# Moving the dense unit between the weighting and the second score group in a four-stage transformer kernel

## The chip, the cores and the metric

The kernel runs on one core of a Trainium2 chip. The metric is the device time of one execution in microseconds; lower is better. The kernel before was timed three times: median 1386.15 us, from 1383.49 to 1388.2.

## The reference

The input x is 4 sequences of 512 tokens with 512 channels, in f32. Four sublayers follow, each with a layer norm ahead and a residual sum behind:

```python
x = x + attention_0(layernorm(x))   # 32 heads of 16, qkv and output with bias, softmax over all keys
x = x + layernorm(x) @ W.T + bias   # W = scale * (code - 128), blocks of 32
x = x + attention_1(layernorm(x))   # 32 heads, rotary angles, causal mask, no bias
x = x + signs_ffn(layernorm(x))     # three layers with +1/-1 weights, relu * 2 between
```

## The kernel before, in words

Each engine runs its own program, written out by hand, and all programs follow one count of slots. Slot s is one step of attention: four heads (a quad of heads, of a pair group g and half) and one block k = s % 4 of 128 keys against all 512 queries. Four slots make a quad v. There are 256 steps, 128 for each of the two attention layers; the batch index goes up every 32 slots. Slots below 0 and above 255 hold only dense work.

In each slot TensorE does (`slot`, lines 1010 to 1029):

- `score_pair(s + 6, 0)` and `(s + 6, 1)`: scores s of a step six slots ahead, of which VectorE takes row maxima (`pair_max`, line 672).
- `shifted_tile(s, h)` for h = 0 to 3 (line 922): the transposed scores with the row maximum already subtracted, into the two banks st0 and st1 in turn. Tile h waits until ScalarE's exponential of tile h - 2 has read that bank (line 921), also across the edge of a slot. ScalarE turns each tile into probs (line 827). In layer 1 GpSimd then zeroes the causal half (`mask`, lines 612 and 613) of all four.
- `weigh(s - 1)` (line 939): the probabilities of the step before times V. It waits for all four exponentials of that step, in layer 1 for the mask.
- `max_transpose` when s % 4 == 2 (line 949): the maxima of the next quad are transposed, copied by ScalarE (line 810) and brought into q_rows by a DMA (line 381).
- `dense(u)`: one unit of the dense work, if the stage table puts one on this slot. Kinds: T is the transpose of a normalized tile (line 963), Q, K, V, O, F are matmuls of 4 x 3 passes (lines 75 to 77), H and Y are those of the last network (lines 1000 to 1007). Dense units in the slots 0 to 255 share the one PSUM bank d.

VectorE and ScalarE evacuate the bank of a unit in the slot behind (`evacuate(done)`). The output of a unit's Q and K goes to DRAM in high and low parts (line 411) and comes back as rows for the scores (line 374). Sums of the softmax go to DRAM and back (lines 388, 396) for the reciprocals (line 789), which go to DRAM too (line 402), and an O unit multiplies them in: DMA, GpSimd (line 554), ScalarE's high part (line 859), GpSimd's low part (line 559). `STAGES` gives the first slot of each stage, `PIECES` the slots at which GpSimd prepares a piece of later weights. All DMAs are issued by SyncE's queue, in its program's order.

Of the kernel before, what the change touches and what calls it, by code (L numbers as in the profile page):

```python
# [9 lines left out]
B, T, C = 4, 512, 512  # L10
HEADS = 32
# [61 lines left out]
def three_pass(pe, out, lhs_hi, lhs_lo, rhs_hi, rhs_lo, first, last):  # L73
# [14 lines left out]
FIRST = -16  # L88
# [18 lines left out]
    (PRE1, 1, 1, 0, 130), (POST0, 0, 3, 1, 149),  # L107
    (PRE1, 1, 2, 0, 164), (PRE1, 1, 3, 0, 182),
    (POST1, 1, 0, 1, 201), (POST1, 1, 1, 1, 222), (POST1, 1, 2, 1, 244),
    (POST1, 1, 3, 1, STEPS + 9),  # L110
)
END = STEPS + 9 + len(POST1) + 1
# [17 lines left out]
FIND = {(u.stage, u.kind, u.n): u.idx for u in UNITS}  # L130
W0_AT = {FIRST + 2: 0, FIRST + 4: 1, FIRST + 6: 2}
ROWS_AT = {FIRST + 6: 0, FIRST + 8: 1, -3: 2}
# [8 lines left out]
def of_step(i):  # L141
# [5 lines left out]
PIECES = ([("ow", 0, k, 3 + 2 * k) for k in range(KT)] + [("ffn", 1, k, 11 + 3 * k) for k in range(KT)]  # L147
          + [("qkv", n, k, 84 + KT * n + k) for n in range(3) for k in range(KT)]
          + [("wo", 0, k, 164 + 2 * k) for k in range(KT)]
          + [("sign", n, k, 199 + KT * n + k) for n in range(3) for k in range(KT)])  # L150
# [26 lines left out]


def norm_ahead(u):
    return 0 if by_vector(u) and STAGES[u.stage][3] else 1  # L180
# [31 lines left out]
def build(nc, io, out):  # L212
    parts_dram = nc.dram_tensor("qk_parts", [2, B, 2, HEADS, len(Q_BLOCKS), HD, T], F32, kind="Internal").ap()
    att_dram = nc.dram_tensor("att_dram", [2, B, 8, 32, QT, KT, P], F32, kind="Internal").ap()
    sum_dram = nc.dram_tensor("sums_dram", [2, QH, T], F32, kind="Internal").ap()
# [3 lines left out]
    with ExitStack() as ctx:  # L219
# [109 lines left out]

        def rows_until(v):  # L330
            return 16 * 4 * (v // 3 + 1)

        with nc.Block() as block:

            @block.sync
            def _(sp):
# [25 lines left out]
                def load_rows(v):  # L362
# [3 lines left out]
                    for kind in "QK":  # L366
                        for n in ((g,) if layer == 0 else (g // 2 * 2, g // 2 * 2 + 1)):
                            kept, uses = part_use(UNITS[FIND[stage, kind, n]])
                            sp.wait_ge(parts_out[kept], 48 * (uses + 1))
                    for rows, n in ((q_rows, 0), (k_rows, 1)):  # L370
                        for odd in range(2):
                            src = parts_dram[layer, b, n, head:head + QH, :, :, :]
                            src = src.rearrange("(u o) e d t -> o (e d) u t", o=2)[odd]
# [10 lines left out]
                def store_attended(v):  # L384
                    layer, b, g, quad, _ = of_step(QT * v)
                    sp.wait_ge(o_copied, v + 1)
                    wait(sp, sums_in, 16 * (v - 1))
                    sp.dma_start(sum_dram[v % 2], o_rows[HD:P:32, :]).then_inc(sums_out, 16)
# [4 lines left out]
                def spread_sums(v):  # L393
                    sp.wait_ge(sums_out, 16 * (v + 1))
                    wait(sp, recs_done, v - 1)
                    sp.dma_start(sums[:, v % 2, :], sum_dram[v % 2].rearrange("h (s x) -> (h s) x", x=16)).then_inc(sums_in, 16)
# [7 lines left out]
                def store_parts(u):  # L404
                    n = 0 if u.kind == "Q" else 1
                    if u.layer == 0:
                        kept, _ = part_use(u)
                        sp.wait_ge(bank_free, u.idx + 1)
                        for block, part in enumerate((Q_BLOCKS, K_BLOCKS)[n]):
                            dst = parts_dram[u.layer, u.b, n, 8 * u.n:8 * u.n + 8, block, :, :]  # L410
                            sp.dma_start(dst, (stage_hi, stage_lo)[part][:, kept, :].bitcast(F32)).then_inc(parts_out[kept], 16)
                    elif u.n % 2:
                        pair, head = order_of("QK", u.idx) - 32, u.n // 2 * 16
                        for e in range(2):
                            sp.wait_ge(qk_low, pair + e)
                            for block, part in enumerate((Q_BLOCKS, K_BLOCKS)[n]):
                                dst = parts_dram[u.layer, u.b, n, head:head + 16, block, 8 * e:8 * e + 8, :]
# [30 lines left out]
                def slot(s):  # L448
# [6 lines left out]
                    for u in (AT.get(s + 5), AT.get(s + 2), AT.get(s + 1)):  # L455
                        if u and u.slot - s == x_ahead(u):
                            load_x(u)
                    if s == FIRST - 4:
                        load_w0(0)
                    if s == FIRST - 2:  # L460
# [4 lines left out]
                        sp.dma_start(angles[:, 0, :], io["L0_attn_attn_qkvb"][0:1, 2 * C:3 * C].to_broadcast([P, C])).then_inc(vb_in, 16)  # L465
# [6 lines left out]
                        load_w0(2)  # L472
                    if s == 88:
# [8 lines left out]
                    if s % QT == 1 and QT < s <= STEPS + 1:  # L482
# [585 lines left out]
```

## Time and profile before

| What | Value |
|---|---|
| Median of three runs | 1386.15 us (1383.49 to 1388.2) |
| The profiled execution's own time | 1383.13 us |
| Its span, first to last instruction | 1379.9 us |
| TensorE busy | 1225.5 us, 89% |
| VectorE, ScalarE, GpSimd busy | 65%, 47%, 39% |
| Mean granted TensorE clock | 0.929 |

The span is a little shorter than the execution's time; the rest is start and end. Busy time of TensorE counts the modelled ends of overlapping matmuls, so a busy TensorE need not be at its peak. The granted clock is the share of 2.4 GHz that the chip allowed; in this trace it is either 1.0 or 0.5 at any moment.

### The profile page before, as it was taken

Reading aid. Unit: us, or ns where it says so; the run is one execution under the profiler, and the core shown is the slowest. Engines: PE = TensorE matmul, PEld = TensorE weight load, DVE = VectorE, ACT = ScalarE, POOL = GpSimd, SP = SyncE. Lnnn points to the kernel's source line nnn. Section 1 sums busy time; section 2 is a strip of 40 time slices with the busy share of each in tenths; the row PEclk is TensorE's granted clock in tenths of the full one; section 3 lists DMA queues with packets and bytes.
Section 4 is the critical chain, followed back from the end, with each engine's and each line's share of the span. In section 5 each row is a group of like instructions: output and inputs, shape, how many; then the busy total and the mean of one; then the engine's idle time right before and its main releaser. Section 6 shows DMA issues by size and latency. Waiting matters only on the chain.

```text
span 1379.9 us, 19847 instructions
## 1 busy us (share of the span) xinstructions
PE 1225.5 (89%) x6720; PEld 673.8 (49%) x6720; DVE 901.5 (65%) x1328; ACT 651.4 (47%) x1357; POOL 531.3 (39%) x778
## 2 busy tenths in 40 slices
PE   5889889999999899989998889998988897889967
PEld 4535424554455444544455454554554454445545
DVE  4575568557855668766786678778675776776233
ACT  3055467555655556555543444444434453544311
POOL 1052313036301783127223584533236445344432
PEclk9989989999999999999989898996998899998988
DMA  5546544563455563454424745454447234253040
GB/s 171 165 152 181 170 92 113 140 197 94 110 136 182 145 174 92 135 169 131 124 65 128 212 102 138 106 161 117 123 135 199 60 87 141 59 133 94 18 122 31
DMA packets 141807, 176.09 MB, mean 128 GB/s; under 512 B 31220, under 2 KB 65652, under 8 KB 141708
## 3 DMA queue, kind: packets, MB, share of 16 engines
q1 hardware_dynamic: 141708, 174.83, 46.3%
q8 instruction: 54, 0.88, 0.3%
q14 instruction: 45, 0.37, 0.1%
HBM read 97.14 MB, written 76.55 MB: 126 GB/s over the span
## 4 chain that ended last, share of the span: by engine, by line
PE 56%; DVE 10%; POOL 9%; DMA 9%; issue 6%; ACT 5%; SPq 5%; POOLq 0%; DVEq 0%; ACTq 0%
PE st L922 10%; PE o L939 10%; PE d L75 8%; PE d L76 7%; PE d L77 7%; PE s L909 4%; DVE row_max L672 3%; ACT probs L827 3%; DMA tmp<-recs_dram 2%; PE d L1000 2%; DMA qk_parts<-stage_hi 2%; PE d L963 2%; PE s L949 2%; DMA k_rows<-qk_parts 1%; DMA sums_dram<-o_rows 1%
## 5 line engine op out<-in xcount | busy, mean ns | idle before, releaser
L827 ACT ACTIVATE probs<-st 128x512 f32<-128x512 f32 (+3 forms) x1024 | 481.1, 518 | 484.5 <-PE st L922 480.3
L672 DVE TENSOR_REDUCE row_max<-s 128x2 f32<-128x1024 f32 (+3 forms) x512 | 516.7, 1019 | 84.1 <-PE s L909 74.3
L922 PE MATMUL st<-q_rows,k_rows 50*128 50x512 f32 (+3 forms) x1024 | 377.3, 437 | 30.4 <-ACT probs L827 14.1
L909 PE MATMUL s<-k_rows,q_rows 48*128 48x512 f32 (+3 forms) x1024 | 341.6, 432 | 22.6 <-DMA k_rows<-qk_parts 15.1
L922 PEld LDWEIGHTS st<-q_rows,k_rows 50*128 50x128 f32 x1024 | 172.6, 198 | 322.5 <-ACT probs L827 204.2
L939 PE MATMUL o<-probs,v_all 128*17 128x512 f32 (+3 forms) x2048 | 248.5, 560 | 10.0 <-POOL probs L613 9.8
L909 PEld LDWEIGHTS s<-k_rows,q_rows 48*128 48x128 f32 x1024 | 154.9, 199 | 32.7 <-DMA k_rows<-qk_parts 17.2
L670 DVE TENSOR_TENSOR s<-s,const 128x256 f32<-128x256 f32 x256 | 108.3, 423 | 66.4 <-PE s L909 63.8
L75 PE MATMUL d<-w_hi,xT_hi 128*128 128x512 f32 x300 | 130.0, 433 | 11.0 <-issue 6.2
L76 PE MATMUL d<-w_lo,xT_hi 128*128 128x512 f32 x300 | 121.3, 404 | 0.0
L77 PE MATMUL d<-w_hi,xT_lo 128*128 128x512 f32 x300 | 120.7, 402 | 0.0
L534 POOL TENSOR_TENSOR max_parts<-row_max,zeros 128x16 fp32r<-128x16 f32 x64 | 16.2, 253 | 264.1 <-DVE row_max L672 263.5
L75 PE MATMUL d<-xT_hi,w_hi 128*128 128x512 f32 x232 | 99.8, 430 | 8.7 <-DVE tmp L721 6.2
L612 POOL TENSOR_TENSOR gate<-zeros 128x1 f32<-128x1 f32 x128 | 24.9, 195 | 202.9 <-ACT probs L827 202.9
L76 PE MATMUL d<-xT_lo,w_hi 128*128 128x512 f32 x232 | 93.6, 403 | 0.0
L77 PE MATMUL d<-xT_hi,w_lo 128*128 128x512 f32 x232 | 93.0, 401 | 0.0
L746 DVE TENSOR_TENSOR xa<-d,xa 128x512 f32<-128x512 f32 x46 | 31.7, 689 | 83.2 <-PE d L77 50.0
L613 POOL TENSOR_SCALAR_AFFINE_SELECT probs<-probs 128x512 f32<-128x512 f32 x128 | 82.3, 643 | 0.0
L939 PEld LDWEIGHTS o<-probs,v_all 128*17 128x17 f32 x2048 | 34.9, 97 | 92.2 <-issue 75.1
L75 PEld LDWEIGHTS d<-w_hi,xT_hi 128*128 128x128 f32 x300 | 59.1, 197 | 39.7 <-issue 17.8
L548 POOL TENSOR_TENSOR stage_lo<-tmp,stage_hi 128x512 fp32r<-128x512 f32 x32 | 40.9, 1285 | 91.7 <-ACT stage_hi L853 91.7
L949 PE MATMUL s<-const,max_parts 128*8 128x128 f32 x256 | 41.0, 285 | 27.5 <-DVE row_max L672 21.9
(137 smaller groups left out, 1549.9 us busy)
## 6 DMA issues: line engine op xcount, KB each, us to landing
qk_parts<-stage_hi SPq DMA_DIRECT2D x128, 256.0 KB
q_rows<-qk_parts SPq DMA_DIRECT2D x128, 192.0 KB, 3.6
k_rows<-qk_parts SPq DMA_DIRECT2D x128, 192.0 KB, 4.4
qk_parts<-stage_lo SPq DMA_DIRECT2D x64, 256.0 KB
att_dram<-o_rows SPq DMA_DIRECT2D x64, 256.0 KB, 3.1
xa<-in_L_attn_x SPq DMA_DIRECT2D x32, 256.0 KB, 5.9
tmp<-att_dram SPq DMA_DIRECT2D x32, 256.0 KB
tmp<-recs_dram SPq DMA_DIRECT2D x32, 256.0 KB
```

The source lines that it names most:

```text
L75: pe.matmul(out, lhs_hi, rhs_hi, start=first, stop=False)
L76: pe.matmul(out, lhs_hi, rhs_lo, start=False, stop=False)
L77: return pe.matmul(out, lhs_lo, rhs_hi, start=False, stop=last)
L548: pool.tensor_tensor(stage_lo[:, e, :], tmp[:, e, :], stage_hi[:, e, :], ALU.subtract).then_inc(qk_low, 1)
L613: pool.affine_select(diagonal, diagonal, [[0, QH], [1, P]], ALU.is_ge, 0.0, base=0, channel_multiplier=-1).then_inc(masked, 1)
L670: dve.tensor_tensor(diagonal, diagonal, masked_by, ALU.add).then_inc(mask_added, 1)
L672: dve.reduce_max(row_max[:, v % 2, qt, first:first + 2], s_banks[:, 2 * i:2 * i + 2, 0:n], AX_X)\
L827: act.activation(probs[:, i % 2, h, q0:T], st_bank[h % 2][:, q0:T], ACT.Exp, scale=SCALE)\
L909: mm = pe.matmul(s_banks[:, bank, 0:n], q_rows[at:at + QK_ROWS, v % 3, pair, qt * P:(qt + 1) * P], k_rows[at:at + QK_ROWS, v % 3, pair, 0: ...
L922: pe.matmul(st_bank[h % 2][:, q0:T], k_rows[at:at + MAX_ROWS, v % 3, h // 2, k * P:(k + 1) * P], q_rows[at:at + MAX_ROWS, v % 3, h // 2, q ...
L939: mm = pe.matmul(o_bank[32 * h:32 * h + HD + 1, q0:T], v_all[:, gb % 3, k, 8 * g + QH * quad + h, :], probs[:, i % 2, h, q0:T], start=k == ...
L949: tr = pe.transpose(s_banks[0:PARTS * QH, 0, qt * P:(qt + 1) * P], max_parts[:, qt, :, :, :].rearrange("p o a u -> p (o a u)").bitcast(F32 ...
```

## The change

In a slot TensorE now does the first score pair, the shifted tiles 0 and 1, the weighting, the dense unit, the maxima's transpose, tile 2, the second score pair, tile 3. VectorE and ScalarE evacuate the unit in its own slot (`evacuate(now)`): ScalarE between exponentials 1 and 2, VectorE between its two row maxima. Normalizing for a T unit is always done one slot ahead. The sums are read back, inverted and stored two to three slots later, with three buffers for sums in DRAM; stages, pieces and the start move by a few slots; the bias of O units is added four slots ahead and their x is loaded six slots ahead. The rows of Q and K in DRAM have another order of axes, and the block that is there twice is written by one DMA.

```diff
-FIRST = -16
+FIRST = -18
@@ STAGES
-    (START0, 0, 0, 0, FIRST), (PRE0, 0, 1, 0, 2),
+    (START0, 0, 0, 0, FIRST), (PRE0, 0, 1, 0, 0),
     (PRE0, 0, 2, 0, 32), (POST0, 0, 0, 1, 48),
     (PRE0, 0, 3, 0, 64), (POST0, 0, 1, 1, 80),
-    (PRE1, 1, 0, 0, 96), (POST0, 0, 2, 1, 115),
...
+    (PRE1, 1, 0, 0, 100), (POST0, 0, 2, 1, 119),
+    (PRE1, 1, 1, 0, 134), (POST0, 0, 3, 1, 153),
+    (PRE1, 1, 2, 0, 168), (PRE1, 1, 3, 0, 186),
+    (POST1, 1, 0, 1, 205), (POST1, 1, 1, 1, 226), (POST1, 1, 2, 1, 247),
+    (POST1, 1, 3, 1, STEPS + 12),
@@
+SUMS_AT = {4 * v + (5 if v == QUADS - 1 else 7): v for v in range(QUADS)}
+RECS_AT = {4 * v + (6 if v == QUADS - 1 else 8): v for v in range(QUADS)}
+RECS_OUT_AT = {4 * v + (7 if v == QUADS - 1 else 9): v for v in range(QUADS)}
@@ x_ahead
-    return (1 if u.layer else 2) if u.kind == "O" else 0
+    return (1 if u.layer else 6) if u.kind == "O" else 0
@@ store_parts
-                        for block, part in enumerate((Q_BLOCKS, K_BLOCKS)[n]):
-                            dst = parts_dram[u.layer, u.b, n, 8 * u.n:8 * u.n + 8, block, :, :]
-                            sp.dma_start(dst, (stage_hi, stage_lo)[part][:, kept, :].bitcast(F32)).then_inc(parts_out[kept], 16)
+                        dst = parts_dram[u.layer, u.b, n, 8 * u.n:8 * u.n + 8, :, :, :].rearrange("h d e t -> (h d) e t")
+                        twice, once = ((0, 2), 2) if n == 0 else ((0, 3, 2), 1)
+                        sp.dma_start(dst[:, slice(*twice), :],
+                                     stage_hi[:, kept, :].bitcast(F32).unsqueeze(1).to_broadcast([P, 2, T]))\
+                          .then_inc(parts_out[kept], 16)
+                        sp.dma_start(dst[:, once, :], stage_lo[:, kept, :].bitcast(F32)).then_inc(parts_out[kept], 16)
@@ SyncE slot, s == FIRST - 2: the value bias
                         load_w0(2)
+                        sp.dma_start(angles[:, 0, :], io["L0_attn_attn_qkvb"][0:1, 2 * C:3 * C].to_broadcast([P, C])).then_inc(vb_in, 16)
@@ GpSimd slot
-                    if now and now.kind == "O" and now.layer == 0:
...
-                        add_bias(now, 0, ob_added)
+                    later = AT.get(s + 4)
+                    if later and later.kind == "O" and later.layer == 0:
...
+                        add_bias(later, 0, ob_added)
@@ ScalarE slot
-                    if done and done.kind != "H":
-                        evacuate(done)
+                    if 0 <= s < STEPS:
+                        exponentials(s, 0)
+                    if s % QT == 0 and 0 < s <= STEPS:
+                        copy_out(s // QT - 1)
+                    if now and now.kind != "H":
+                        evacuate(now)
                     if s in W0_AT:
                         w0_high(W0_AT[s])
-                    if 0 <= s < STEPS:
-                        exponentials(s, 0)
...
+                    if s % QT == 2 and 0 <= s + 2 < STEPS:
+                        copy_max((s + 2) // QT)
                     if 0 <= s < STEPS:
                         exponentials(s, 1)
+                    if now and now.kind == "H":
+                        evacuate(now)
@@ TensorE slot
-                    if 0 <= s < STEPS:
-                        shifted_tile(s, 0)
                     if 0 <= j < STEPS:
                         score_pair(j, 0)
                     if 0 <= s < STEPS:
+                        shifted_tile(s, 0)
                         shifted_tile(s, 1)
                     if 0 < s <= STEPS:
                         weigh(s - 1)
+                    if now:
+                        dense(now)
+                    if s % QT == 2 and 0 <= s + 2 < STEPS:
+                        max_transpose((s + 2) // QT)
                     if 0 <= s < STEPS:
                         shifted_tile(s, 2)
                     if 0 <= j < STEPS:
                         score_pair(j, 1)
                     if 0 <= s < STEPS:
                         shifted_tile(s, 3)
-                    if s % QT == 2 and 0 <= s + 2 < STEPS:
-                        max_transpose((s + 2) // QT)
-                    if now:
-                        dense(now)
```

On TensorE, in a full slot of the first half, the kernel before has this order; st is a shifted tile, s a score, o the weighting, d a dense unit:

```order
L77 MATMUL d<-xT_hi,w_lo 128x512
L922 MATMUL st<-q_rows,k_rows 128x512
L909 MATMUL s<-k_rows,q_rows 128x512 x2
L922 MATMUL st<-q_rows,k_rows 128x512
L939 MATMUL o<-probs,v_all 17x512 x4
L922 MATMUL st<-q_rows,k_rows 128x512
L909 MATMUL s<-k_rows,q_rows 128x512 x2
L922 MATMUL st<-q_rows,k_rows 128x512
L75 MATMUL d<-w_hi,xT_hi 128x512
```

The same place of TensorE in the changed kernel (its lines are three further down):

```order
L77 MATMUL d<-xT_hi,w_lo 128x512
L925 MATMUL st<-q_rows,k_rows 128x512
L912 MATMUL s<-k_rows,q_rows 128x512 x2
L925 MATMUL st<-q_rows,k_rows 128x512
L912 MATMUL s<-k_rows,q_rows 128x512 x2
L925 MATMUL st<-q_rows,k_rows 128x512 x2
L942 MATMUL o<-probs,v_all 17x512 x4
L75 MATMUL d<-w_hi,xT_hi 128x512
```

Between one dense unit and the next all four shifted tiles now follow one another ahead of the weighting; before, the weighting stood between them.

On ScalarE, around T units of the first half, the kernel before evacuates (xT_hi<-d) ahead of the four exponentials (probs<-st):

```order
L827 ACTIVATE probs<-st 128x512 [waits st_tile] x3
L834 ACTIVATE xT_hi<-d 128x4x128 [waits unit_done]
L827 ACTIVATE probs<-st 128x512 [waits pv_done,st_tile]
L827 ACTIVATE probs<-st 128x512 [waits st_tile] x3
L810 ACTIVATE max_rows<-s 8x512 [waits max_in,maxT_done]
```

ScalarE in the changed kernel around a T unit:

```order
L830 ACTIVATE probs<-st 128x512 [waits pv_done,st_tile]
L830 ACTIVATE probs<-st 128x512 [waits st_tile]
L837 ACTIVATE xT_hi<-d 128x4x128 [waits unit_done]
L830 ACTIVATE probs<-st 128x512 [waits st_tile] x2
```

The evacuation moved from ahead of exponential 0 to between exponentials 1 and 2, and the copy of the maxima, which stood behind exponential 3, stands ahead of exponential 2 too.

## Rows read from the trace of the kernel before

**Rows 1.** The page's first line.

```profile
span 1379.9 us, 19847 instructions
```

**Rows 2.** Windows: length, busy of PE, PEld, DVE, ACT, POOL; PEclk, DMA share, GB/s.

```profile
80.00:680.00 600.00, 564.18 (x3116) 284.11 (x3116) 397.21 (x465) 341.04 (x638) 221.98 (x245) 0.98 0.50 139
680.00:1290.00 610.00, 541.12 (x3128) 304.15 (x3120) 433.90 (x760) 274.70 (x656) 266.94 (x476) 0.89 0.46 120
...
189.04:215.53 26.49, 22.31 (x138) 7.83 (x138) 21.20 (x23) 19.38 (x37) 5.24 (x10) 1.00 0.50 123
215.53:228.71 13.18, 13.18 (x84) 5.68 (x85) 12.75 (x17) 10.79 (x22) 7.62 (x9) 1.00 0.38 84
...
304.67:312.27 7.60, 6.17 (x33) 3.35 (x32) 3.15 (x4) 3.39 (x6) 6.59 (x9) 1.00 0.44 122
...
960.69:1027.29 66.60, 62.04 (x349) 37.75 (x348) 46.52 (x80) 25.41 (x61) 19.65 (x39) 0.95 0.45 125
...
1082.96:1136.99 54.03, 51.13 (x301) 28.71 (x300) 37.49 (x63) 26.37 (x63) 22.94 (x42) 0.94 0.29 71
```

**Rows 3.** Timeline of a full slot, first half: start, us, engine, line, operation.

```profile
250.38 0.50 PE L922 MATMUL st<-q_rows,k_rows 50*128 50x512 f32 x1
...
250.49 0.69 ACT L841 ACTIVATE stage_hi<-d,qkv_bias 128x512 fp32r<-128x512 f32 x1 [2.10 <-PE d L77]
...
251.05 1.05 PE L939 MATMUL o<-probs,v_all 128*17 128x512 f32 x8
...
252.04 0.50 PE L922 MATMUL st<-q_rows,k_rows 50*128 50x512 f32 x1
...
252.69 0.50 PE L75 MATMUL d<-xT_hi,w_hi 128*128 128x512 f32 x1
...
255.66 0.50 PE L922 MATMUL st<-q_rows,k_rows 50*128 50x512 f32 x1
```

**Rows 4.** Timeline of a slot without a dense unit, first half.

```profile
194.03 0.50 PE L922 MATMUL st<-q_rows,k_rows 50*128 50x512 f32 x1
...
194.56 2.27 ACT L827 ACTIVATE probs<-st 128x512 f32<-128x512 f32 x4 [0.81 <-PE st L922]
...
195.70 0.49 PE L922 MATMUL st<-q_rows,k_rows 50*128 50x512 f32 x1
...
196.12 1.05 PE L939 MATMUL o<-probs,v_all 128*17 128x512 f32 x8
```

**Rows 5.** Timeline of a transposing unit and the tile behind it.

```profile
221.17 0.66 PE L963 MATMUL d<-const,tmp 128*128 128x128 f32 x4
...
221.75 0.50 PE L922 MATMUL st<-q_rows,k_rows 50*128 50x512 f32 x1
```

**Rows 6.** Timeline of a slot of the second half, tile 2 to mask.

```profile
767.43 0.44 PE L922 MATMUL st<-q_rows,k_rows 50*128 50x384 f32 x1
...
767.90 0.87 ACT L827 ACTIVATE probs<-st 128x384 f32<-128x384 f32 x2 [0.66 <-PE st L922]
...
769.00 0.64 POOL L613 TENSOR_SCALAR_AFFINE_SELECT probs<-probs 128x512 f32<-128x512 f32 x1
```

**Rows 7.** Timeline, second half: tile 2 to the weighting behind a rotated pair.

```profile
1028.62 0.38 PE L922 MATMUL st<-q_rows,k_rows 50*128 50x256 f32 x1
...
1029.03 0.66 ACT L827 ACTIVATE probs<-st 128x256 f32<-128x256 f32 x2 [0.66 <-PE st L922]
...
1032.34 1.06 PE L939 MATMUL o<-probs,v_all 128*17 128x256 f32 x8 [0.45 <-POOL probs L613]
```

**Rows 8.** Groups (busy us, mean ns, idle before) and one row of the waits.

```profile
L559 POOL TENSOR_TENSOR xT_lo<-tmp,xT_hi 128x512 fp32r<-128x512 f32 x32 | 41.1, 1285 | 33.4 <-ACT xT_hi L859 33.4
...
L859 ACT ACTIVATE xT_hi<-tmp 128x512 fp32r<-128x512 f32 x32 | 20.2, 632 | 36.4 <-POOL tmp L554 31.1 <-PE st L77 5.3
...
PEld st L922 <- DMA q_rows<-max_rows: 23.1, 18, 4.5
```

**Rows 9.** The chain in order of time: start, us; two matmuls of dense units.

```profile
44.85 0.43 PE st L76
...
48.67 0.23 PE st L76
```

More of the change, by code:

```diff
@@ L143, in of_step @@
     return i // (STEPS // 2), i // BATCH % B, i % BATCH // 8, i // QT % 2, i % QT
[L147 to L150, printed above, removed]
+PIECES = ([("ow", 0, k, 3 + 2 * k) for k in range(KT)] + [("ffn", 1, k, 12 + 4 * k) for k in range(KT)]
+          + [("qkv", n, k, 92 + KT * n + k) for n in range(3) for k in range(KT)]
+          + [("wo", 0, k, 166 + 2 * k) for k in range(KT)]
+          + [("sign", n, k, 203 + KT * n + k) for n in range(3) for k in range(KT)])
 PIECE_AT = {slot: i for i, (_, _, _, slot) in enumerate(PIECES)}
@@ L394, in spread_sums @@
                     sp.wait_ge(sums_out, 16 * (v + 1))
-                    wait(sp, recs_done, v - 1)
-                    sp.dma_start(sums[:, v % 2, :], sum_dram[v % 2].rearrange("h (s x) -> (h s) x", x=16)).then_inc(sums_in, 16)
+                    wait(sp, recs_done, v)
+                    sp.dma_start(sums[:, v % 2, :], sum_dram[v % 3].rearrange("h (s x) -> (h s) x", x=16)).then_inc(sums_in, 16)
                 def store_recs(v):
@@ L416, in store_parts @@
                             for block, part in enumerate((Q_BLOCKS, K_BLOCKS)[n]):
-                                dst = parts_dram[u.layer, u.b, n, head:head + 16, block, 8 * e:8 * e + 8, :]
+                                dst = parts_dram[u.layer, u.b, n, head:head + 16, 8 * e:8 * e + 8, block, :]
                                 sp.dma_start(dst, (stage_hi, stage_lo)[part][:, e, :].bitcast(F32)).then_inc(parts_out[e], 16)
@@ L491, in slot @@
                         store_x(done)
[L492 to L495 removed]
+                    if s in RECS_OUT_AT:
+                        store_recs(RECS_OUT_AT[s])
                     if s % QT == 0 and 0 < s <= STEPS:
@@ L796, in slot @@
                             statistics(u)
-                    if soon and soon.kind == "T" and by_vector(soon) and norm_ahead(soon) == 1:
+                    if soon and soon.kind == "T" and by_vector(soon):
                         normalize(soon)
+                    if now:
+                        evacuate(now)
+                    if 0 <= s + LEAD < STEPS:
+                        pair_max(s + LEAD, 1)
+                    if now and now.kind in "QK" and now.layer == 1 and now.n % 2:
+                        combine(now)
                     if s in W0_AT:
@@ L839, in evacuate @@
                         act.wait_ge(unit_done, u.idx + 1)
-                        wait(act, parts_out[kept], 48 * uses)
+                        wait(act, parts_out[kept], stored(uses))
                         act.activation(stage_hi[:, kept, :], src[:, :], ACT.Identity, bias=b).then_inc(qk_high, 1)
```

79 lines of the change are left out of this document (28 added, 51 removed).

## The prediction

> **What bounds the kernel now.** I read the stretches first [rows 2]. In the first half of the slots TensorE is busy 564 of 600 us at a granted clock of 0.98, in the second half 541 of 610 us at 0.89. So TensorE sets the time, and the next question is what one slot on it looks like. The timeline of a full slot of the first half [rows 3] shows no gap at all: shifted scores at 250.38, weighting at 251.05, the other shifted scores at 252.04, the dense unit at 252.69, the next slot at 255.66. That is 0.67 + 0.99 + 0.65 + 2.97 = 5.28 us, all of it TensorE's own work.
>
> The timeline of a slot without a dense unit [rows 4] shows what lies under that. It lasts 3.09 us though its matrix work is only 2.3. From the shifted tile at 194.03 ScalarE needs until 194.56 to begin, then two exponentials, and only after the second can the next slot's odd tile (195.70) and the weighting (196.12) start: 2.09 us from the third tile to the weighting. The two score banks st0 and st1 force this: tiles 0 and 1 of the next slot overwrite what exponentials 2 and 3 of this slot read. In a full slot of before, the 2.97 us of the dense unit lie exactly between the third tile and the next weighting, so this chain is free there.
>
> **The change on TensorE.** After it the order is scores, tiles 0 and 1, weighting, dense unit, tile 2, scores, tile 3. The dense unit now stands between exponentials 0 and 1 and their tiles 2 and 3, where ScalarE had already kept up with a weighting alone. Between tile 2 and the next weighting nothing is left but two score pairs and tiles. The chain of 2.09 us [rows 4] becomes part of every dense slot. I take 2.05 for it, since the odd tile no longer shares its turn with a score. A full slot is then 2.05 + 0.99 + 2.97 = 6.01 us against 5.28: +0.73, call it 0.74 with the turn. The bounds for this one step: +0.3, if ScalarE starts tile 2 earlier than the row shows, and +0.9, if the full 2.09 and a late evacuation add.
>
> First half (counted from the stage table as changed: 70 full dense slots and 27 transposing ones in slots 0 to 127): 70 x 0.74 = 52 us. In 24 of them (Q and K of layer 0) ScalarE now evacuates the dense bank ahead of exponential 2: the evacuation begins 0.11 after the next tile was issued and takes 0.69 [rows 3], less 0.11 of overlap, so the exponentials start at 0.69 and not 0.53 [rows 4]: 24 x 0.16 = 4 us. A transposing slot lasts 3.3 us on the mean now (four in 13.18 [rows 2]) because its transposes, 0.58 us on TensorE [rows 5], fit under the same chain. After: 2.05 + 0.99 + 0.58, and 0.1 to 0.25 for the evacuation ahead of exponential 2, some 3.8 with the group maximum in one slot of four: +0.5 to +0.7, 27 x 0.6 = 16 us. Slots with no dense unit keep their chain: 0.
>
> Second half: here the weighting also waits for the causal mask on GpSimd. For a tile of 384 columns [rows 6] the third tile goes at 767.43, the exponentials end at 768.77, the mask at 769.64: 2.29 us to the weighting with 0.08 for the signal. The other tiles of a quad have 512, 256 and 128 columns; scaling the exponentials (0.54 each for 512, 0.33 for 256 [rows 4, 7]) gives 2.55, 2.28, 2.02 and about 1.75, together 8.6. The weightings shrink with the columns from 0.99 [rows 3]; I take 2.8 for the four, an estimate by columns. With four dense units (11.9) and the maximum's transposes (0.53) a quad is 23.8 us, 12 slots 71.5. Where a rotated pair is finished, four times in such a stage, GpSimd has its low part ahead of the mask in its order, and that waits for a copy which ScalarE makes only after exponential 3. The row pair 1028.62 to 1032.34 [rows 7] shows it: 3.72 us from tile to weighting where 2.02 is usual. It was half covered; now it is bare: 4 x 1.7 = 7. So 78.3 against the 66.6 us of the twelve slots of now [rows 2], +11.7 for each of three stages: 35 us. The hidden-layer slots: 4.5 us now (54.03 for twelve [rows 2]); after, 8.6 + 2.8 + 0.5 + 4 x 2.05 = 20.1 for four, so 5.03: 25 x 0.53 = 13 us. The other 51 dense slots of this half (16 O, 6 F, 29 T) already hold stalls and half-clock stretches as long as the new chain; I take 0 for them, bounds -20 and +30.
>
> Output units have one more chain: attended values are split by ScalarE (0.63) after exponential 3, then by GpSimd (1.29) [rows 8], and the dense unit needs both. Before, the previous dense unit covered them. Now only tile 1 and the weighting do (0.42 + 0.99): 28 x 0.5 = 15 us.
>
> **The other edits.** Biases are added four slots earlier, the attention input is loaded six slots ahead, sums are read two to three slots later. What they can give back is the idle time of TensorE around output units: 1.4 us of 7.6 in the window at 304.67 [rows 2], and over the four such places of the first half some 12 us; I take -12 (bounds 0 and -25, the latter with the second half). In stores of Q and K one DMA writes the repeated block, and rows merge in the loads; SyncE's queue gets shorter, but TensorE waits little for it. Against it: the maxima's transpose now stands behind the dense unit, so copy, DMA into q_rows and the first tile have one slot (about 6.4 us) and not one and a dense unit (8). TensorE waited 23.1 us for this DMA in 18 places already [rows 8]; where the slot between is short I add 1 us in some six places: +6 (0 to +20). The transposes' own wait on the row maxima goes, since VectorE has the whole dense unit for them now; the 0.53 above is without it. The start: the value bias is loaded behind the third weight block, so VectorE waits some us for it; the first scores come two dense units later and no longer wait for their rows. Taken at 0, bounds -6 and +6. The tail moves three dense units from inside the slots to behind them: 0.
>
> **The clock.** Of the two levels (2.4 and 1.2 GHz) the lower one costs 0.43 us a matmul instead of 0.23 [rows 9]. In the window 189.04 to 215.53 TensorE was busy 84% and held 1.00; the second half, at 89%, had 0.89, which is 22% of its time at the low level. With the bare chain TensorE works about 4.75 of 5.96 us there, 80%. I take 35% low of 670 us, so 100 us more, at (0.43 - 0.23) / 0.43 = 0.47 and a busy share of 0.8: +35. Bounds 0 and, were the whole half low, over +400. The Trainium skill speaks against this change here: "TensorE: Matmul & The Clock Gate", section "A second HAM failure mode: psum-queue depth-cycling", says that short idles between groups of matmuls, repeated at each iteration, can make the clock swing between its levels. Its own result would be the second rival below; that the first half's short slots held 1.00 speaks against it.
>
> **The sum.** 52 + 4 + 16 + 35 + 13 + 15 - 12 + 6 + 35 = +164 us on the profiled execution's 1383.1 us (span 1379.9 [rows 1] and 3 around it): 1547. The median of the runs lies 3 us above that execution, so 1550.
>
> **Rivals.**
> 1. The chain is bare but milder, or the waits removed are worth more: +25 to +85, 1410 to 1470, say 1440. For it: 70 us of TensorE's idle time in the second half (610 - 541 [rows 2]). Against it: the chain is read straight off a slot, and ScalarE can't start before tile 2 is there.
> 2. The clock swings in the second half: low for 60 to 70% there instead of 35. That is 200 us more at the low level, x 0.47 x 0.8 = +75, and if the first half joins in for half of its time +110 more: 1625 to 1740. For it: the half-clock stretches of now come after just such stretches of short idles. Against it: 84% busy held the full clock.
> 3. Faster. The place is the second half: if the earlier biases and later sums took away every idle us of both halves (36 + 69) and half of the low clock went with them (0.22 x 610 x 0.47 / 2 = 31), 136 us come back. Were the bare chain then worth less than 136, the kernel would be quicker; with the chain at a third of my sum (55 us) it ends at 1386 - 136 + 55 = 1305. It decides from the point where a full slot grows by less than about 0.5 us.
> 4. The order does not do what it says, for instance because the exponentials are released sooner than in the rows, and nothing changes: 1386.
>
> **How the numbers follow.** The forecast (1480 to 1625) has 0.63, rival 1 0.14, rival 2 0.15, rival 3 0.05, rival 4 0.03. The forecast's own range is 1480 to 1625. With rival 1 down to 1440 and rival 2 up to 1650 I give 1440 to 1650; about 0.2 is left out. A measurement of this kernel tells some 0.3%, 4 us, from no change. Faster by more than that 0.05, within it 0.02, slower 0.93.
>
> **What would show it.** In the profile after: a full slot of the first half at 5.9 to 6.1 us with an idle time of TensorE ahead of the weighting that ends with ScalarE's probs, and no gap around the dense unit; the shifted tiles waiting for ScalarE's probs by far the longest of TensorE's waits; in the second half the weighting waiting for GpSimd's mask in nearly every slot, longest where a pair is finished. It is wrong if full slots stay under 5.5 us, if the waits are for DMAs or VectorE, or if the mean clock of the second half is over 0.9.

## The result, and the profile after

The changed kernel takes 1592.62 us (median of 4 runs, 1586.27 to 1597.29) against 1387.18 us before: the ratio is 1.147, 95% interval 1.140 to 1.154. The forecast was 1550 us, in a range from 1440 to 1650. The kernel lost 205 us where the sum had 164.

The page of the changed kernel, in the lines that answer to the table and to [rows 1]:

```profile
span 1595.0 us, 19818 instructions
PE 1358.7 (85%) x6720; PEld 753.3 (47%) x6720; DVE 903.3 (57%) x1328; ACT 650.4 (41%) x1357; POOL 527.3 (33%) x778
...
PE 58%; POOL 12%; ACT 11%; issue 11%; DMA 4%; DVE 3%; SPq 1%; POOLq 0%; ACTq 0%; DVEq 0%
```

VectorE, ScalarE and GpSimd have the same busy time as before, to 4 us. What grew is TensorE's busy time (by 133 us) and its idle time (by 82). The busy time grew by the lower clock in part only: in the first half the mean clock is 0.97 before and after, and yet the busy time of that half is 620.82 us where it was 571.70. There the count grew, as far as the rows show: the first matmul of a row is counted with 0.50 us (259.28 below) and those behind it with 0.39 or 0.40. So busy and idle time together are the loss, and their split says little.

Windows of the changed kernel (length, busy of PE, PEld, DVE, ACT, POOL, then clock, DMA share, GB/s): twelve full slots of the first half, all slots of the first half, all of the second, and one slot of the second half in which a rotated pair is finished.

```profile
232.45:307.36 74.91, 71.31 (x348) 39.05 (x349) 37.20 (x41) 33.81 (x63) 6.34 (x10) 1.00 0.53 156
...
69.81:744.32 674.51, 620.82 (x3116) 308.56 (x3117) 399.52 (x465) 346.09 (x646) 216.08 (x239) 0.97 0.44 121
...
744.32:1499.70 755.38, 617.86 (x3139) 357.34 (x3139) 434.66 (x760) 271.86 (x657) 263.79 (x476) 0.83 0.37 98
...
836.55:848.69 12.14, 8.12 (x29) 4.80 (x29) 4.27 (x8) 2.77 (x7) 3.25 (x4) 0.72 0.42 131
```

The first half took 609.1 us before (from slot 0 at 72.88 us to slot 128 at 681.98), the second 611.7, the tail 86.2. After, it is 674.5, 755.4 and 95.3, and slot 0 begins 3 us earlier. So +65 in the first half, +144 in the second, +9 in the tail. The twelve full slots last 6.24 us each where the same work took 5.45; they hold the full clock. The second half has 0.83, before it had 0.89 [rows 2]. The last window is one single slot, 145, of 12.14 us.

The timeline of a full slot of the changed kernel (start, us, engine, line, operation), which answers to [rows 3] and [rows 4]:

```profile
257.47 0.90 PE L925 MATMUL st<-q_rows,k_rows 50*128 50x512 f32 x2 [0.45 <-ACT probs L830]
...
258.29 1.05 PE L942 MATMUL o<-probs,v_all 128*17 128x512 f32 x8
...
259.28 0.50 PE L75 MATMUL d<-xT_hi,w_hi 128*128 128x512 f32 x1
...
262.22 0.50 PE L925 MATMUL st<-q_rows,k_rows 50*128 50x512 f32 x1
...
262.33 0.69 ACT L844 ACTIVATE stage_hi<-d,qkv_bias 128x512 fp32r<-128x512 f32 x1 [2.32 <-PE d L77]
...
262.91 1.07 ACT L830 ACTIVATE probs<-st 128x512 f32<-128x512 f32 x2
...
263.56 0.50 PE L925 MATMUL st<-q_rows,k_rows 50*128 50x512 f32 x1 [0.35 <-ACT probs L830]
```

Weighting to dense unit 0.99, dense unit to tile 2 2.94. From tile 2 at 262.22 the next slot's first tile has to wait, through the evacuation and exponential 2, until 263.56: a chain that was hidden under the dense unit before.

The changed kernel's waits (engine and line, the one waited for, us in total, times, longest):

```profile
POOL gate L619 <- ACT probs L830: 427.3, 112, 8.3
...
PEld st L925 <- ACT probs L830: 148.7, 351, 1.1
...
DVE tmp L728 <- POOL stage_lo L555: 97.4, 12, 9.2
...
PE o L942 <- POOL probs L620: 79.6, 123, 2.3
PEld o L942 <- POOL probs L620: 72.1, 84, 2.4
...
PEld d L75 <- DVE tmp L729: 34.3, 12, 4.3
...
PE st L925 <- ACT probs L830: 42.8, 138, 0.7
...
PE d L75 <- DVE tmp L729: 24.6, 12, 3.4
```

In the second half the weighting waits for the mask in 123 places. Twice a 12 stands beside DVE tmp: twelve times VectorE waits for GpSimd's stage_lo, and twelve times TensorE's dense unit waits for VectorE. That is a ring that the forecast didn't have: each part of it waits for another, as the timeline below shows.

### The profile page after: what moved, and what is told of

It is laid out like the page before. It is cut to its first block, busy times and chain, and to the rows that moved or that the text cites. A ratio compares the mean times of both kernels' runs of the same rounds, so it can differ in the third digit from the quotient of the medians.

```text
span 1595.0 us, 19818 instructions
## 1 busy us (share of the span) xinstructions
PE 1358.7 (85%) x6720; PEld 753.3 (47%) x6720; DVE 903.3 (57%) x1328; ACT 650.4 (41%) x1357; POOL 527.3 (33%) x778
## 4 chain that ended last, share of the span: by engine, by line
PE 58%; POOL 12%; ACT 11%; issue 11%; DMA 4%; DVE 3%; SPq 1%; POOLq 0%; ACTq 0%; DVEq 0%
PE o L942 11%; PE st L925 10%; PE d L75 10%; PE d L76 8%; PE d L77 8%; ACT probs L830 7%; POOL probs L620 4%; DMA k_rows<-qk_parts 3%; POOL stage_lo L555 2%; PE s L912 2%; PE d L966 2%; PE s L952 2%; POOL gate L619 1%; PE d L1003 1%; ACT max_rows L813 1%
## 5 line engine op out<-in xcount | busy, mean ns | idle before, releaser
L925 PE MATMUL st<-q_rows,k_rows 50*128 50x512 f32 (+3 forms) x1024 | 380.9, 448 | 46.4 <-ACT probs L830 42.8
L942 PE MATMUL o<-probs,v_all 128*17 128x512 f32 (+3 forms) x2048 | 256.6, 576 | 79.8 <-POOL probs L620 79.6
L925 PEld LDWEIGHTS st<-q_rows,k_rows 50*128 50x128 f32 x1024 | 177.7, 196 | 264.2 <-ACT probs L830 148.7
L912 PE MATMUL s<-k_rows,q_rows 48*128 48x512 f32 (+3 forms) x1024 | 252.8, 419 | 29.3 <-ACT max_rows L813 11.0
L912 PEld LDWEIGHTS s<-k_rows,q_rows 48*128 48x128 f32 x1024 | 131.7, 199 | 62.7 <-issue 34.5
L75 PE MATMUL d<-xT_hi,w_hi 128*128 128x512 f32 x232 | 112.3, 484 | 27.9 <-DVE tmp L729 24.6
L813 ACT ACTIVATE max_rows<-s 8x512 fp32r<-8x512 f32 x64 | 37.4, 584 | 180.7 <-PE s L952 180.7
L76 PE MATMUL d<-xT_lo,w_hi 128*128 128x512 f32 x232 | 104.4, 450 | 0.0
L77 PE MATMUL d<-xT_hi,w_lo 128*128 128x512 f32 x232 | 103.0, 444 | 0.0
L75 PEld LDWEIGHTS d<-xT_hi,w_hi 128*128 128x128 f32 x232 | 51.7, 223 | 82.4 <-issue 34.4
```

Of the source, the lines that this page charges most:

```text
L75: pe.matmul(out, lhs_hi, rhs_hi, start=first, stop=False)
L76: pe.matmul(out, lhs_hi, rhs_lo, start=False, stop=False)
L77: return pe.matmul(out, lhs_lo, rhs_hi, start=False, stop=last)
L813: act.activation(max_rows[:, :], s_banks[0:PARTS * QH, 0, :], ACT.Copy).then_inc(max_copied, 1)
L912: mm = pe.matmul(s_banks[:, bank, 0:n], q_rows[at:at + QK_ROWS, v % 3, pair, qt * P:(qt + 1) * P], k_rows[at:at + QK_ROWS, v % 3, pair, 0: ...
L925: pe.matmul(st_bank[h % 2][:, q0:T], k_rows[at:at + MAX_ROWS, v % 3, h // 2, k * P:(k + 1) * P], q_rows[at:at + MAX_ROWS, v % 3, h // 2, q ...
```

## The experiments

### The whole split into its two halves: order and movements

`moves_only` has everything of the change but the order of the slot, on all three engines at once (normalizing for T units is as before too):

```diff
 # from the changed kernel: the slot functions of TensorE, VectorE, ScalarE as before
-                    if now:
-                        dense(now)
...
                     if 0 <= s < STEPS:
                         shifted_tile(s, 3)
+                    if s % QT == 2 and 0 <= s + 2 < STEPS:
+                        max_transpose((s + 2) // QT)
+                    if now:
+                        dense(now)
```

> The changed kernel with the order of the slot put back on TensorE, VectorE and ScalarE; stages, pieces, sums, biases and the stores of Q and K stay as changed. Theory A (the place of the dense unit carries the whole loss, the movements are a small gain): 1375 us, between 1360 and 1390, a full slot of the first half at 5.28 us without idle time of TensorE. Theory B (the movements share in the loss, through later sums or the later start): over 1400 us. Theory C (nothing of the movements matters): 1387 within 4.

Measured: 1352.96 us, ratio to the kernel before 0.977 (0.970 to 0.983). A repeat beside other kernels gave 1352.05 us, ratio 0.976 (0.972 to 0.980):

> The kernel with the movements and the old order of the slot once more, beside the next three. Its ratio to the kernel before was 0.977; all theories: 0.970 to 0.980.

The window of its twelve full slots of the first half, in the repeat:

```profile
214.34:278.96 64.62, 64.62 (x349) 36.23 (x348) 37.27 (x40) 34.77 (x65) 7.81 (x12) 1.00 0.62 182
```

TensorE is busy in all 64.62 us of it, where the changed kernel needs 74.91 for the same twelve units. Of the theories A is nearest, but its range of 1360 to 1390 is missed: the movements are worth some 35 us and not 12. This kernel is faster than both.

`order_only` is the kernel before with the changed order of TensorE, VectorE and ScalarE and nothing else.

> The kernel before with only the order of the slot changed on the three engines. Theory A: as slow as the changed kernel or slower, 1610 us (1590 to 1650), because the bias of an output unit is now added on GpSimd behind the mask of the same slot while VectorE waits for it. Theory B (movements share in the loss): well under 1590. Theory C (movements don't matter): 1593 within 5.

Measured: 1638.16 us, ratio 1.180 (1.174 to 1.187), inside theory A's range. The order alone costs 240 us above the movements (1593 against 1353) and 248 us without them (1638 against 1390, the kernel before in that comparison). The movements are worth 35 to 45 us on either side, so the two halves add up but for some 10 us. The order was changed on TensorE, VectorE and ScalarE together; no run shows what the order of one of them costs alone.

### The ring of the rotated pairs

In the changed kernel the slot at 836.55 is one of the twelve long ones. Its timeline, from the exponentials to the dense unit:

```profile
832.38 0.50 PE L75 MATMUL d<-xT_hi,w_hi 128*128 128x512 f32 x1
...
836.55 0.93 PE L925 MATMUL st<-q_rows,k_rows 50*128 50x384 f32 x2 [0.39 <-ACT probs L830]
...
836.87 1.15 ACT L856 ACTIVATE stage_hi<-tmp 128x512 fp32r<-128x512 f32 x2
...
837.58 1.26 POOL L555 TENSOR_TENSOR stage_lo<-tmp,stage_hi 128x512 fp32r<-128x512 f32 x1 [5.60 <-ACT stage_hi L856]
...
838.95 0.63 POOL L620 TENSOR_SCALAR_AFFINE_SELECT probs<-probs 128x512 f32<-128x512 f32 x1
...
839.55 1.28 POOL L555 TENSOR_TENSOR stage_lo<-tmp,stage_hi 128x512 fp32r<-128x512 f32 x1
839.73 1.05 PE L942 MATMUL o<-probs,v_all 128*17 128x512 f32 x8 [2.25 <-POOL probs L620]
...
840.93 0.69 DVE L728 TENSOR_TENSOR tmp<-d,angles 128x512 f32<-128x512 f32 x1 [7.03 <-POOL stage_lo L555]
...
841.54 0.68 DVE L729 TENSOR_TENSOR tmp<-d,angles 128x512 f32<-128x512 f32 x1
...
842.28 0.79 PE L75 MATMUL d<-xT_hi,w_hi 128*128 128x512 f32 x1 [1.50 <-DVE tmp L729]
```

Read it from the end. The dense unit at 842.28 waits for VectorE to empty bank d of the unit before. VectorE writes that unit into tmp, which still holds the last rotated pair until GpSimd has made both low parts. GpSimd makes them with the mask between, and waits for the high parts, which ScalarE makes only after exponential 3. Exponential 3 in its turn stands behind the last dense unit. The 0.79 us of the last row (0.50 in the first row, the first dense matmul of the slot before) show that the clock had fallen by then. A stage has three such slots and not four, since its fourth pair has no rotated unit behind it that would have to wait; four stages make the twelve, and the first stage lies in the first half.

`after_pairs` moves the high parts between exponentials 1 and 2 of the slot before, and both low parts ahead of that slot's mask:

```diff
@@ ScalarE slot
                     if 0 <= s < STEPS:
                         exponentials(s, 0)
+                    if done and done.kind in "QK" and done.layer == 1 and done.n % 2:
+                        turned_high(done)
...
-                    if twice and twice.kind in "QK" and twice.layer == 1 and twice.n % 2:
-                        turned_high(twice)
@@ GpSimd slot
-                    pair = twice and twice.kind in "QK" and twice.layer == 1 and twice.n % 2
+                    pair = done and done.kind in "QK" and done.layer == 1 and done.n % 2
...
                     if pair:
-                        low_of_turned(twice, 0)
+                        low_of_turned(done, 0)
+                    if pair:
+                        low_of_turned(done, 1)
                     if STEPS // 2 <= s < STEPS:
                         mask(s)
-                    if pair:
-                        low_of_turned(twice, 1)
```

> The changed kernel, in which the high and low parts of a rotated pair are made one slot earlier, under the dense unit: ScalarE between exponentials 1 and 2, GpSimd ahead of the mask. Theory A (the twelve slots of 11 to 13 us wait in a ring: dense unit on VectorE's evacuation, that on GpSimd's low part, that on ScalarE's high part behind exponential 3): these slots fall to about 6.3 us, 12 x 5.3 = 64 us, and some 10 more behind the mask: 1520 us (1505 to 1540). Theory B (they are long because of the clock): they stay over 9 us, 1575 or more.

Measured: 1515.07 us, ratio 1.092 (1.086 to 1.098), so 78 us less than the changed kernel. The same slot in this kernel, in a window and by the wait of its dense unit's bank:

```profile
811.03:817.42 6.39, 5.61 (x29) 3.17 (x29) 3.19 (x7) 1.96 (x5) 0.78 (x2) 1.00 0.76 241
...
DVE tmp L728 <- PE d L77: 46.7, 16, 3.9
```

It lasts 6.39 us and not 12.14, and VectorE no longer waits for GpSimd but for TensorE. Theory A stands, theory B falls: with the ring gone the slots are short and hold the full clock, so there the low clock followed the ring.

### The chain of the exponentials and the mask

`after_short_exp` shortens exponentials 2 and 3 to 128 columns, so it leaves out part of the probabilities of half the heads:

```diff
-                        act.activation(probs[:, i % 2, h, q0:T], st_bank[h % 2][:, q0:T], ACT.Exp, scale=SCALE)\
+                        end = q0 + P if pair else T
+                        act.activation(probs[:, i % 2, h, q0:end], st_bank[h % 2][:, q0:end], ACT.Exp, scale=SCALE)\
```

> The changed kernel, in which exponentials 2 and 3 of each step cover only the first 128 of their columns, so probabilities of half the heads are left out in part. Theory A (exponentials 2 and 3 are bare between tile 2 and the weighting): every slot of the first half loses about 0.65 us (97 dense, 31 others somewhat less), the second half 0.3 on the mean: 1475 us (1455 to 1500). Theory B (the dense unit's new place costs by something else, the clock or VectorE): under 20 us gained, 1575 or more.

Measured: 1477.1 us, ratio 1.064 (1.057 to 1.070), 116 us less. TensorE's timeline of one full slot of it:

```profile
237.28 0.48 PE L926 MATMUL st<-q_rows,k_rows 50*128 50x512 f32 x2
237.68 1.05 PE L943 MATMUL o<-probs,v_all 128*17 128x512 f32 x8
238.67 0.50 PE L75 MATMUL d<-xT_hi,w_hi 128*128 128x512 f32 x1
...
242.72 0.57 PE L926 MATMUL st<-q_rows,k_rows 50*128 50x512 f32 x2
```

237.28 to 242.72 is 5.44 us. The two tiles wait for nothing, and the weighting follows 0.40 behind them. The same twelve full slots as above:

```profile
220.11:287.94 67.83, 66.80 (x349) 38.43 (x349) 37.20 (x41) 26.48 (x63) 6.37 (x10) 1.00 0.58 173
```

They last 5.65 us each and not 6.24. The two exponentials are 0.64 us shorter together (0.44 and not 1.08), and 0.59 of it comes off the slot. Theory A stands: it is the bare chain. The ring was left in: its slots still last 10 to 13 us in this kernel.

`pairs_no_mask` is `after_pairs` without the mask, so it leaves out the zeroing of the causal half:

```diff
-                    if layer:
-                        pe.wait_ge(masked, i - STEPS // 2 + 1)
-                    else:
-                        pe.wait_ge(exp_done, QH * i + QH)
+                    pe.wait_ge(exp_done, QH * i + QH)
@@ GpSimd slot
-                    if STEPS // 2 <= s < STEPS:
-                        mask(s)
```

> The kernel with the early pairs (1515 us), with the causal mask left out: GpSimd doesn't zero the half of the probabilities and the weighting waits for exponential 3 alone. Theory A (in the second half GpSimd's mask is a bare link of the chain from tile 2 to the weighting, 0.94 us in each of 128 slots): 115 us less, 1400 us (1375 to 1425). Theory B (another wait stands right behind the mask, VectorE's row maxima or the evacuation): 50 us less or under, 1465 or more.

Measured: 1443.84 us, ratio 1.040 (1.036 to 1.045): 71 us less than `after_pairs`, between the two theories. The expectation mis-read the link. The mask lasts 0.94 us from exponential 3 to the weighting, but without it the weighting still has tile 1 ahead, some 0.42. Bare are only the 0.52 between: 128 x 0.52 = 67 us. The quad of slots 143 to 146 shows it: 5.29 + 5.46 + 6.39 + 6.51 us with the mask, 4.69 + 5.02 + 5.80 + 6.06 without, 0.52 a slot. In these slots nothing else stands right behind it. The mean clock of the half rose too (0.87 to 0.91, below), so a part of the 71 us may be the clock's.

### What the movements gain, one at a time

All of these are `moves_only` with one movement undone. `moves_old_bias` adds the bias in the unit's own slot:

```diff
-    return (1 if u.layer else 6) if u.kind == "O" else 0
+    return (1 if u.layer else 2) if u.kind == "O" else 0
@@ GpSimd slot
-                    later = AT.get(s + 4)
+                    later = now
```

> The kernel with the movements and the old order of the slot, in which the bias of an output unit is added in its own slot and its x loaded two slots ahead, as before. Theory A (GpSimd's bias stood in the chain of the output units, 1.3 us behind the low part of the next): 12 to 18 us slower than moves_again. Theory B (the gain is in the start or in the stores of Q and K): within 3 us of it.

Measured: 1366.9 us (1361.62 to 1369.17), ratio 0.986 (0.981 to 0.990) against 0.976 (0.972 to 0.980) of `moves_again` beside it: 15 us. Theory A stands.

`moves_old_layout` writes Q and K in the old order of axes with three DMAs a unit:

```diff
-    parts_dram = nc.dram_tensor("qk_parts", [2, B, 2, HEADS, HD, len(Q_BLOCKS), T], F32, kind="Internal").ap()
+    parts_dram = nc.dram_tensor("qk_parts", [2, B, 2, HEADS, len(Q_BLOCKS), HD, T], F32, kind="Internal").ap()
...
+                        for block, part in enumerate((Q_BLOCKS, K_BLOCKS)[n]):
+                            dst = parts_dram[u.layer, u.b, n, 8 * u.n:8 * u.n + 8, block, :, :]
+                            sp.dma_start(dst, (stage_hi, stage_lo)[part][:, kept, :].bitcast(F32)).then_inc(parts_out[kept], 16)
```

> The kernel with the movements and the old order of the slot, in which Q and K lie in DRAM in the old order of axes and three DMAs write a unit's parts. Theory A (a shorter queue of SyncE lets the maxima come in time): 3 to 10 us slower than moves_again. Theory B (TensorE hardly waits for that queue): within 3 us.

Measured: 1365.6 us (1362.81 to 1377.14), ratio 0.987 (0.982 to 0.991): 13.5 us, more than theory A had. Its slot 0 begins at 73.6 us, that of `moves_again` at 66.0; that is over half of it. TensorE's waits for rows and maxima are longer too, first in `moves_again`:

```profile
PE s L921 <- DMA k_rows<-qk_parts: 10.8, 6, 3.8
...
PEld st L934 <- DMA q_rows<-max_rows: 15.7, 12, 7.3
```

and the same two in `moves_old_layout`:

```profile
PE s L918 <- DMA k_rows<-qk_parts: 15.2, 10, 3.9
...
PEld st L931 <- DMA q_rows<-max_rows: 22.5, 15, 10.0
```

But the two profiled executions lie only 7.6 us apart (1362.81 and 1355.22), and from slot 0 to the end both take 1287 us. So in these traces all of the difference lies ahead of slot 0, and the longer waits cost nothing that can be seen. Where the other 6 us of the medians come from isn't shown, nor what the axes and the third DMA are worth each.

`moves_old_start` puts the start back: `FIRST = -16`, the second batch's units from slot 2, the weights' and the value bias's loads in the old order.

> The kernel with the movements and the old order of the slot, in which the start is as before: first slot -16, the second batch's units from slot 2, weight blocks and value bias in the old order. Theory A (the start gives the 7 us by which slot 0 comes earlier): 6 to 10 us slower than moves_again, slot 0 at 73 us. Theory B (those us come from the stores of Q and K): within 3 us.

Measured: 1348.83 us, ratio 0.974 (0.969 to 0.978). No difference from `moves_again` is shown (the intervals lie over one another); the start gives nothing. Theory B stands: the 7 us at slot 0 come from the stores. Slot 0 begins at 61.0 us here, 5 before `moves_again` and not at 73, as fewer dense units stand ahead of it; they come back inside the slots.

`moves_old_sums` reads, inverts and stores the sums two slots earlier again: `SUMS_AT`, `RECS_AT`, `RECS_OUT_AT` at 4v + 5, 4v + 6, 4v + 7.

> The kernel with the movements and the old order of the slot, in which sums are read, inverted and stored two slots earlier again, as in the kernel before. Theory A (later sums free SyncE's queue, which waited for the sums' way through DRAM, and with it the DMA of the maxima): 5 to 12 us slower, 1361. Theory B (the gain of the movements is all in the order of the piece loads and the start): 1353 within 3.

Measured: 1359.18 us (1353.72 to 1363.03), ratio 0.980 (0.977 to 0.984). That is 6 to 7 us above `moves_only`, which ran in another comparison; against the kernel before, the ratios lie 5 us apart, and the intervals overlap. Perhaps a gain of the sums, not settled.

`moves_old_piece_loads` issues `load_piece` ahead of the maxima's DMA again.

> The kernel with the movements and the old order of the slot, in which SyncE issues a piece's load again ahead of the maxima's DMA in a slot. Theory A (the five DMAs of a quantized piece kept the maxima back, 3.7 us of idle time of TensorE in one slot and some more near the start of the first half): 5 to 12 us slower, 1361, slots 16 to 23 at 34 us or more instead of 27. Theory B (the gain is in the sums): 1353 within 3.

Measured: 1348.02 us, ratio 0.973 (0.970 to 0.977). Theory A falls: slots 16 to 23 take 26.2 us here and 26.9 in `moves_only`. (The 37.6 before hold two dense units more; slots 18 to 23 alone took 27.0 there and 20.9 in `moves_only`.) The order of these DMAs alone does not bring back the long slot of the kernel before, slot 19 with 6.52 us, in which TensorE waits 3.1 us for the DMA of the maxima. It comes back neither with the old sums nor with the old start, each by itself; whether it comes from the pieces' slots or from several movements together isn't shown.

`moves_pairs` tries the cure of the ring in the old order: high parts between exponentials 1 and 2, both low parts ahead of the mask, two slots behind the unit.

> The kernel with the movements and the old order of the slot (1353 us), in which the high part of a rotated pair is made between exponentials 1 and 2 and both low parts ahead of the mask. Theory A (the old order too has a piece of the ring bare, 1.2 us in some 12 to 24 slots of the second half): 1343 us (1330 to 1350). Theory B (the 1.15 us that ScalarE now spends ahead of exponential 2 come out again behind the dense unit): 1355 to 1370.

Measured: 1349.16 us (1345.47 to 1353.06), ratio 0.973 (0.970 to 0.976). It lies 3 to 4 us under `moves_only`, with overlapping intervals, so a gain is not settled. It is inside theory A's range, without its 10 us; theory B's 1355 lies above all six runs (1353.06 the longest). In the old order little of the ring is bare: in `moves_again` VectorE waits 22.8 us for stage_lo, where the changed kernel has 97.4, and TensorE's matmuls wait 6.2 us for VectorE's tmp, where it has 24.6.

## Why the prediction was right, and where it was not

**The bare chain: right in place and size.** A full slot of the first half was forecast at 6.01 us, with 0.16 more where ScalarE evacuates Q and K. The twelve slots have 6.24 on the mean, the maximum's transposes (0.13 on the mean) among it. A transposing slot was forecast at 3.8 and lasts 3.63 to 4.34, four of them 15.5 us. The gap ahead of the tiles ends with ScalarE's probs, as was said. `after_short_exp` shows the cause: 0.64 us off two exponentials took 0.59 off the slot.

**The second half's quad: right where nothing else disturbs it.** 23.8 us were forecast for four full slots. The four without the ring, slots 143 to 146 of `after_pairs`, sum up to 23.65. A hidden-layer quad was forecast at 20.1; slots 219 to 222 have 4.38 + 4.53 + 5.48 + 5.60 = 19.99. These are the quads at the full clock. (The forecast took 0.54 us for an exponential of 512 columns; in [rows 4] four take 2.27, 0.57 each, which is too little to matter here.) The whole of the first hidden-layer stage, twelve slots, in the changed kernel and then in `moves_again`:

```profile
1267.12:1330.99 63.87, 55.23 (x303) 31.81 (x301) 38.68 (x65) 24.49 (x62) 22.75 (x41) 0.92 0.26 65
```

```profile
1070.58:1123.71 53.13, 50.25 (x301) 28.00 (x300) 37.59 (x63) 26.36 (x63) 22.90 (x42) 0.96 0.27 74
```

It grew by 10.7 us where 6.4 were forecast beside the clock's term. And the other 51 dense slots of the second half, taken at 0 but for the output units' 8 us, grew by 29.5 from `moves_again` to the changed kernel, summed slot by slot: that 0 was not right, though it lies inside its bounds. How much of either is the clock's isn't separated.

**The step that failed: the rotated pair.** It was sized at 4 x 1.7 us in each of three stages, 20 us, as a delay of the mask alone. I followed GpSimd's low part into the mask and not into VectorE's next evacuation, which waits for the same low parts, nor from there into bank d and the next dense unit. Measured, the ring and the low clock behind it are worth 78 us. It also bites in the first half, in three slots of 11.5 to 12.3 us of the first rotated stage, where I had put nothing. One of them:

```profile
615.48:626.96 11.48, 8.27 (x29) 4.76 (x29) 4.79 (x7) 3.49 (x8) 2.50 (x2) 0.70 0.81 231
```

That is 58 us too little.

**The term that was mis-sized: the movements.** -12 us were taken with bounds 0 and -25; they are worth 35 (`moves_only`). The earlier bias gives 15, near the term. The stores of Q and K, which I took at 0 because "TensorE waits little" for that queue, give 13.5, over half of it ahead of slot 0. A last 5 to 7 may come from the sums. So the 35 lie outside the bounds.

These two errors stand against each other: 164 + 58 - 23 is 199, near the 205 measured. That the total came as near as 1550 to 1593 is luck in this part: the order alone, measured at 240 us, was forecast at 176 (164 and the 12 of the movements). What does bear the forecast out is the order without the ring: its terms but for the movements and the pair's 20 add up to 156 us, and `after_pairs` lies 162 above `moves_only`.

**The clock: the size was met, and partly for another reason.** I took 35% of the second half at the low level; a granted 0.83 is 34%, some 257 us where it was 135. But with the ring gone the clock of this half is 0.87 in 687 us, and without the mask 0.91 in 619 us:

```profile
724.50:1411.70 687.20, 587.08 (x3138) 338.92 (x3138) 434.17 (x760) 276.75 (x657) 264.34 (x476) 0.87 0.41 108
```

```profile
722.75:1341.50 618.75, 556.85 (x3138) 323.98 (x3138) 432.15 (x760) 274.75 (x657) 168.39 (x223) 0.91 0.44 120
```

A granted 0.87 of 687 us is 179 at the low level, 44 more than before. By the forecast's own factors (0.47 and 0.8) that is 17 us and not 35: a part of the 35 us belongs to the ring, and the bare chain alone lowered the clock less than I had thought. The twelve full slots of the first half, each with a gap of some 0.3 us, held 1.00 throughout. The Trainium skill's rule on short idles between groups ("TensorE: Matmul & The Clock Gate", "A second HAM failure mode: psum-queue depth-cycling") is not borne out by those; in the second half the clock swings as it says, and it swings less with each wait that was taken out (0.83, 0.87, 0.91). Rival 2, with 60 to 70% low, did not come.

**The signs named beforehand**: the full slot, the mask's wait in nearly every slot and the clock under 0.9 came. "No gap around the dense unit" did not hold in the twelve slots of the ring. The tiles' wait for ScalarE's probs is the longest of TensorE's weight loads (148.7 us), but of its matmuls the longest is that for the mask (79.6 against 42.8), so "by far" was too much. And waits for VectorE, which were to speak against the forecast, came with the ring.

**The output units**: 0.74 + 0.5 us each forecast. The twelve of the first half last 6.83 us on the mean, in `moves_again` 5.74: 1.09 more, right to 0.2.

**Start and tail**: slot 0 comes 3 us earlier, the tail is 9 us longer. I took both at 0. In `moves_again` the tail takes 93.9 us, so nearly all of its growth comes with the three units moved behind the slots, and not with the order.

## What to carry to other kernels

A unit of work that fills a gap on its engine is worth what it covers: before moving it, read the same loop where the unit is missing, since that slot (3.09 us here) shows the chain that will be bare in every other. Follow each consumer of a late result and not the first alone: in the slot shown, GpSimd's low part held up the weighting for 1.7 us more than without the ring, and through VectorE's buffer and the accumulator bank the next dense unit for 1.5 more (3.4 at most, in another slot). And split a change that has two halves before judging it; here its movements alone make the kernel 2.4% faster than before, while its order alone makes it 18% slower.

The Trainium skill ("Perfetto Trace Analysis", "Optimization Strategy") reads the same gap repeated through a stretch as a hint that buffers are too few. The rows here fit that: by the program's waits, two banks st0 and st1 for four tiles make the chain of 2.09 us [rows 4]. That a third bank would shorten it isn't shown; it wasn't tried, since the kernel's eight banks all have a use (four for scores, two for tiles, one for the weighting, one for the dense unit).

## What the runs showed of the hardware

In all twelve slots of the ring the clock fell to its lower level, 1.2 GHz, before the first dense matmul, which took 0.79 or 0.80 us and not 0.50; the slots had a granted clock of 0.69 to 0.74. TensorE was idle 3.1 to 4.7 us in each, in one wait of 3.0 to 3.4 (first half) or in two, of 2.1 to 2.3 ahead of the weighting and 0.6 to 2.2 ahead of the dense unit. In `after_pairs` the clock fell in none of the twelve. The slot shown was 5.7 us longer with the ring, of which 3.2 were TensorE's own additional idle time (4.02 against 0.78 us).

Short regular gaps left the clock alone in some stretches: the twelve full slots of the first half held 1.00 with 0.3 us of idle time each, and so did the last rotated stage of `after_pairs`, with 9 us of idle time in 71:

```profile
1053.41:1124.59 71.18, 62.09 (x348) 38.91 (x349) 47.18 (x81) 27.27 (x63) 21.24 (x38) 1.00 0.44 119
```

Yet the second half of `after_pairs` has 0.87 as a whole. Its trace has 23 falls there, and shortly before none of them is a gap between matmuls longer than 1.0 us. So long waits are not all that brings the clock down, and what tells these stretches from the others isn't shown.
